# First-layer attention: scores from float32 q and k in four 32-row strips instead of bfloat16 stacks built through memory

## The chip, the core and the metric

One NeuronCore of a Trainium2 chip runs the whole program. The metric is the device time of one execution in microseconds; before the change the median of three runs is 519.8 us (519.58 to 520.38).

## The reference

Four images of 64 by 64 pixels are cut into tokens on three levels and fused to 256 tokens of 192 numbers; 128 text tokens are appended, which gives 384 tokens per batch. Two layers follow. The first is attention with 12 heads of 16 numbers and a ReLU in place of softmax, then a soft mixture of 32 experts of hidden size 768. The second is an attention with a decay mask and a feed-forward part with ternary weights. What the change touches is the first attention, for a batch `b` and a head `hd` (x is the normalized token matrix, 384 by 192):

```python
qkv = x @ W_attn + b_attn                  # 384 x 576: q, k, v of 192 each, 12 heads of 16
s   = relu((q[hd] @ k[hd].T) / sqrt(16))   # 384 x 384, queries by keys
s   = where(key <= query, s, 0)            # causal
o[hd] = s @ v[hd]                          # 384 x 16
h   = h + concat(o)
```

## The kernel before

Everything is written out by hand: `steps()` gives a list of steps, and every engine runs those of the steps that it has a function for, in the order of the list. Engines meet through semaphores. Each matmul job gets one of the eight PSUM banks in turn (`plan_banks`); `refill` makes TensorE wait until the previous job of that bank has been read out, `drained` is what the reader signals.

For one batch of the first layer: `norm` (VectorE) writes normalized tokens, `turn` (TensorE) transposes them, and ScalarE and VectorE split the result in a high and a low part (`xT_h`, `xT_l`, `xT_s`). `qkv` (L1091) makes q and k transposed, features by tokens, in three jobs of 128 features; `v` makes v, tokens by features.

Scores are bfloat16 matmuls. To keep float32 accuracy, q and k are each split in three bfloat16 parts: ScalarE writes the first (L627) and second (L619), VectorE the remainder (L904), GpSimd the third (L517). Eight products of parts are wanted, and they are summed by one matmul over 128 rows, 8 products of 16 features: `qs` and `ks` hold, for every head, the right part in every group of 16 rows. That regrouping of partitions goes through memory: SyncE writes the parts to the tensors `q_parts` and `k_parts` (L442 to L452), waits for all six writes, and reads them back as stacks with six transfers per batch (L459). The next batch's writes stand behind these reads in SyncE's list, and the first two experts' weights (L435, called at L464) behind the stacks of all four batches.

The score tile of a head is 384 keys by 384 queries with only the causal blocks: `near` holds the three diagonal blocks of 128, `far` the three others (a 128 by 256 and a 128 by 128 matmul). VectorE empties `near` with the mask (L925), ScalarE `far` with a ReLU (L639), into `att`, which has room for eight heads. `mix` (L1255) multiplies four heads' `att` with v, each head in its own strip of 32 columns of the array; `vpad` is v with 16 zero columns behind each head, 128 by 3456 floats that GpSimd clears at the start. `join` (L1266) transposes the result back, and VectorE adds it to `h` (L934). The step `attend(b, g)` makes scores of heads 4g to 4g+3 and the mix of the group before.

After the first attention come `logits`, `peak`, `weigh`, `slots` and so on for 12 tiles of 128 tokens, then the loop over 32 experts (L1325, L1331, L1341), then the second layer. L1331 is of use here: it runs 64-row matmuls in pairs, one on the upper and one on the lower 64 rows of the array.

At the start GpSimd gathers pixels with 42 indirect transfers (L494, L498, L502), and SyncE loads weights over its queue.

Of the kernel before, what the change touches and what calls it, by code (L numbers as in the profile page):

```python
# [31 lines left out]
P = 128  # L32
# [23 lines left out]
PRODUCTS = ((0, 0, 1, 3), (3, 0, 2, 3), (6, 0, 0, 2))  # L56


def steps():
# [8 lines left out]
    def attend(b, *groups):  # L68
        return [("attend", b, g) for g in groups]

    attention = [
# [5 lines left out]
        ("turn_h", 0, 0), ("turn_l", 0, 0), ("turn", 0, 0), ("norm", 0, 1), ("fuse", 3, 1), ("stats", 0, 3),  # L77
        ("qkv", 0), ("turn", 0, 1), ("stats", 0, 2), ("turn_h", 0, 1), ("turn_l", 0, 1), ("v", 0),
        ("norm", 0, 2), ("qkv", 1), *turn(0, 2), ("v", 1), ("norm", 0, 3), ("qkv", 2), ("turn", 0, 3),
        ("turn_h", 0, 3), ("v", 2), ("turn_l", 0, 3), *attend(0, 0, 1, 2), ("qkv", 3), *attend(0, 3), ("v", 3),  # L80
        ("join", 0), *attend(1, 0, 1), ("stats", 1, 0), *attend(1, 2), ("norm", 1, 0), *attend(1, 3),
        *attend(2, 0), ("join", 1), *attend(2, 1, 2), ("turn_h", 1, 0, 0), ("stats", 1, 1),
        ("turn_l", 1, 0, 0), ("turn", 1, 0, 0), *turn(1, 0, 1), *attend(2, 3), *attend(3, 0), ("norm", 1, 1),
        ("join", 2), ("logits", 0), ("peak", 0), *attend(3, 1, 2), ("weigh", 0), *attend(3, 3),
        ("stats", 1, 2), ("join", 3)]
# [45 lines left out]
def jobs_of(step):  # L131
# [23 lines left out]
    if kind == "attend":  # L155
        b, g = n
        scores = [(s, b, h) for h in range(HG * g, HG * g + HG) for s in ("near", "far")] if g < NG else []
        return scores + ([("mix", b, g - 1)] if g else [])
# [36 lines left out]
def build(nc, x0, x1, x2, idx, txt, w0, w1t, w2t, wf, tok_b, bf, interp1, interp2, ident_in, causal_in,  # L195
# [4 lines left out]
    q_dram = nc.dram_tensor("q_parts", [NB, 3, D, T], BF16).ap()  # L200
    k_dram = nc.dram_tensor("k_parts", [NB, 5, D, T], BF16).ap()

    with ExitStack() as ctx:
# [13 lines left out]
        bias_col = sb("bias_col", [P, 24])  # L217
        tokb_c, baqk_c, bqqk_c, fb1_c = (bias_col[:, 0:3], bias_col[:, 3:6], bias_col[:, 7:10],
                                         bias_col[:, 11:17])
        scale_c = bias_col[:, 17:18]  # L220
        st6 = sb("st6", [P, NB, NT, 6])
# [19 lines left out]
        def region(name, *variants):  # L241
# [3 lines left out]
            for n, variant in enumerate(variants):  # L245
# [35 lines left out]
        (prep, (sq, w0_s, w1_s, w2_s, wf_s, i1_s, i2_s), attn, (parts, resid, wa_h), moe, (eok,),  # L281
# [16 lines left out]
            [("qs", [P, 2, HEADS, T], BF16), ("ks", [P, 2, HEADS, T], BF16), ("att", [P, 2 * HG, 2, T], F32),  # L298
             ("oT", [P, NG, T], F32), ("vpad", [P, 3, NT, HEADS, 2 * HS], F32)],
            [(None, [P, SLOTS + CWT], F32), ("parts", [P, 2, 3, 3, T], BF16), ("resid", [P, 2, T], F32),  # L300
             ("wa_h", [P, 2, 3 * D], F32R)],
# [14 lines left out]
        qs, ks, att, oT, vpad = attn  # L316
        slotsT, cwT, ex, dw, cw = moe

        def raw(ap):
# [24 lines left out]
        part1_ready, resid_ready, part2_ready, parts_ready = (  # L344
            sem(n) for n in ("part1_ready", "resid_ready", "part2_ready", "parts_ready"))
        parts_out = sem("parts_out")
        stacks_in = [sem(f"stacks_in{r}") for r in range(2)]
# [50 lines left out]
        def _(sp):  # L398
# [19 lines left out]
            sp.dma_start(baqk_c, ba_qk).then_inc(attn_in, 16)  # L418
# [18 lines left out]
            for b in range(NB):  # L437


                r = b % 2  # L440
                sp.wait_ge(parts_ready, 3 * b + 1)
                sp.dma_start(q_dram[b, :, 0:P].rearrange("s p t -> p s t"), parts[:, r, 0, :, :]  # L442
                             ).then_inc(parts_out, 16)
                sp.wait_ge(parts_ready, 3 * b + 2)
                sp.dma_start(q_dram[b, :, P:D].rearrange("s p t -> p s t"), parts[0:DR, r, 1, :, :]
                             ).then_inc(parts_out, 16)
                for to, n in ((0, 3), (3, 2)):
                    sp.dma_start(k_dram[b, to:to + n, 0:DR].rearrange("s p t -> p s t"),
                                 parts[DR:P, r, 1, 0:n, :]).then_inc(parts_out, 16)
                sp.wait_ge(parts_ready, 3 * b + 3)  # L450
                for to, n in ((0, 3), (3, 2)):
                    sp.dma_start(k_dram[b, to:to + n, DR:D].rearrange("s p t -> p s t"),  # L452
                                 parts[:, r, 2, 0:n, :]).then_inc(parts_out, 16)
                sp.wait_ge(parts_out, 96 * (b + 1))
                if b >= 2:
                    await_fill(sp, ("far", b - 2, HEADS - 1))
                for slot, qp, kp, n in PRODUCTS:
                    for to, dram, part in ((qs, q_dram, qp), (ks, k_dram, kp)):
                        sp.dma_start(  # L459
                            to[HS * slot:HS * (slot + n), r, :, :],  # L460
                            dram[b, part:part + n].rearrange("s (d h) t -> (s d) h t", d=HS),
                        ).then_inc(stacks_in[r], 16)
# [113 lines left out]
        def _(act):  # L576
# [44 lines left out]
            def do_qkv(b):  # L621
                act.wait_ge(attn_in, 64)
                for m in range(3):
                    p = await_fill(act, ("qkv", b, m))
                    if b >= 2 and m == 0:
                        act.wait_ge(parts_out, 96 * (b - 1))
# [5 lines left out]
            def do_v(b):  # L632
                part2(b, 2)
# [877 lines left out]
```

## Time and profile before

| | |
|---|---|
| median of the runs | 519.8 us |
| profiled execution | 521.6 us, of which the program's span is 519.8 us |
| TensorE busy | 442.0 us (85%), 3242 matmuls |
| VectorE, ScalarE, GpSimd busy | 287.1, 192.4, 160.0 us |
| granted TensorE clock | 0.911 of full, mean |

The profiled execution lies 1.8 us above the median. Busy times are averages over stages; the first attention lies between about 76 us (first `qkv`) and 175 us (second `logits`) of the span. The chain of waits goes backward from the last instruction and names at each step what released it; a DMA on it means that every engine was waiting for that transfer or for what hung on it. The expert loop is from about 253 to 397 us, and TensorE works there without a gap.

### The profile page before, as it was taken

To read this page: it belongs to the slowest core of one execution; us is meant where nothing else is said; L and a number is where in the kernel's file an instruction comes from. 1 tells how busy PE (TensorE), PEld (TensorE's weight loads), DVE (VectorE), ACT (ScalarE), POOL (GpSimd) and SP (SyncE) were. 2 spreads that over 40 slices of the span, in tenths; PEclk is the share of its full clock that TensorE was granted. 3 is DMA by queue.
4 is the path that set the end of the run, shared out by engine and by line. 5 is a ranking of instruction groups with operands and counts; after the bars stand their busy time and mean duration, and the time that the engine had idled before them with its cause. 6 is when DMAs were issued, how large, how long until landed. Compare 5 with 4: busy or idle time off the path is not lost.

```text
span 519.8 us, 8907 instructions
## 1 busy us (share of the span) xinstructions
PE 442.0 (85%) x3242; PEld 371.8 (72%) x3242; DVE 287.1 (55%) x697; ACT 192.4 (37%) x450; POOL 160.0 (31%) x170
## 2 busy tenths in 40 slices
PE   2829968598468899999699999999998999974987
PEld 2714547477356655555489999999998999964987
DVE  0624476567256788988423333333335465688886
ACT  3011015365144335525244434443442043443432
POOL 6777614311000366757300000000000023247452
PEclk9975558889687999999899999999999999997889
DMA  7910003998893000001237777777760000000002
GB/s 235 266 18 5 5 0 104 214 198 194 220 196 156 1 1 0 1 1 58 124 111 274 274 271 270 276 270 271 274 264 0 1 1 1 1 1 1 1 23 69
DMA packets 21493, 60.45 MB, mean 116 GB/s; under 512 B 4736, under 2 KB 15152, under 8 KB 16336
## 3 DMA queue, kind: packets, MB, share of 16 engines
q1 hardware_dynamic: 20080, 59.34, 37.2%
q0 software_dynamic: 1376, 0.59, 0.7%
q8 instruction: 26, 0.43, 0.3%
q14 instruction: 11, 0.09, 0.1%
HBM read 54.03 MB, written 5.90 MB: 115 GB/s over the span
## 4 chain that ended last, share of the span: by engine, by line
PE 60%; DVE 12%; DMA 10%; POOL 6%; issue 6%; SPq 3%; ACT 3%; DVEq 0%; ACTq 0%
PE ps L1091 20%; PE ps L1341 13%; PE ps L1325 8%; DMA k_parts<-parts 7%; PE ps L1331 5%; POOL g L502 3%; PE ps L1292 3%; DMA ks<-k_parts 2%; POOL g L498 1%; PE ps L1180 1%; SPq L459 1%; PE ps L1298 1%; PE ps L1179 1%; PE ps L1193 1%; ACT q_h L699 1%
## 5 line engine op out<-in xcount | busy, mean ns | idle before, releaser
L993 DVE TENSOR_TENSOR eok<-ps,eb_s 32x192 f32 x128 | 45.3, 354 | 98.6 <-PE ps L1341 97.3
L681 ACT ACTIVATE hT<-ps,eb_s 128x128 f32<-128x128 f32 x192 | 52.9, 376 | 53.6 <-PE ps L1331 53.5
L1341 PE MATMUL ps<-ew,hT 128*128 128x192 f32 x384 | 70.7, 334 | 0.7 <-ACT hT L681 0.7
L1341 PEld LDWEIGHTS ps<-ew,hT 128*128 128x128 f32 x384 | 61.5, 190 | 4.6 <-ACT hT L681 0.9
L1325 PE MATMUL ps<-slotsT,ew 128*128 128x128 f32 x384 | 49.4, 280 | 2.5 <-DVE cwT L972 2.5
L1325 PEld LDWEIGHTS ps<-slotsT,ew 128*128 128x128 f32 x384 | 48.0, 196 | 2.9 <-issue 2.7
L561 POOL MEMSET q_l<- 64x768 f32 x1 | 0.7, 732 | 147.3 <-DVE eok L993 147.3
L527 POOL TENSOR_TENSOR dw<-ex,sm 128x512 f32<-128x512 f32 x24 | 24.6, 1048 | 46.7 <-DVE sm L963 46.7
L502 POOL DMA_INDIRECT g<-in_x,idx_s x32 | 34.6, 1080 | 9.8 <-issue 9.8
L925 DVE SCALAR_TENSOR_TENSOR att<-ps,causal 128x384 f32<-128x384 f32 x48 | 24.3, 552 | 23.1 <-PE ps L1236 21.9
L510 POOL TENSOR_TENSOR rstd<-veps,mhalf 128x3 f32<-128x3 f32 x16 | 13.8, 860 | 75.4 <-DVE veps L874 45.4
L1236 PE MATMUL ps<-qs,ks 128*128 128x128 bf16 x144 | 18.8, 248 | 19.5 <-DMA ks<-k_parts 18.4
L1091 PE MATMUL ps<-eok,cwT 128*128 128x192 f32 x192 | 32.4, 327 | 1.7 <-DVE eok L993 1.7
L1091 PEld LDWEIGHTS ps<-eok,cwT 128*128 128x128 f32 x192 | 31.1, 190 | 2.0 <-DVE eok L993 2.0
L1331 PE MATMUL ps<-slotsT,ew 64*128 64x128 f32 x384 | 30.4, 291 | 0.0
L639 ACT ACTIVATE att<-ps 128x384 f32<-128x384 f32 x48 | 20.7, 501 | 25.7 <-PE ps L1241 24.1
L1236 PEld LDWEIGHTS ps<-qs,ks 128*128 128x128 bf16 x144 | 11.9, 113 | 22.9 <-issue 20.4
L1331 PEld LDWEIGHTS ps<-slotsT,ew 64*128 64x128 f32 x384 | 24.3, 189 | 4.0 <-issue 0.2
L1193 PE MATMUL ps<-ident,xn 128*128 128x128 f32 (+1 forms) x96 | 15.3, 295 | 12.7 <-DVE xn L880 11.4
L1292 PE MATMUL ps<-dw,xn 128*128 128x512 f32 x48 | 23.8, 614 | 1.4 <-POOL dw L527 1.4
L532 POOL TENSOR_TENSOR cw<-ex,sm 128x1024 f32<-128x1024 f32 x12 | 22.9, 1912 | 1.0
L1193 PEld LDWEIGHTS ps<-ident,xn 128*128 128x128 f32 (+1 forms) x96 | 11.4, 136 | 15.4 <-DVE xn L880 12.4
(210 smaller groups left out, 992.7 us busy)
## 6 DMA issues: line engine op xcount, KB each, us to landing
ew<-in_ew SPq DMA_DIRECT2D x32, 1152.0 KB, 5.2
qs<-q_parts SPq DMA_DIRECT2D x8, 432.0 KB, 7.3
ks<-k_parts SPq DMA_DIRECT2D x8, 432.0 KB, 8.8
q_parts<-parts SPq DMA_DIRECT2D x4, 288.0 KB, 11.6
k_parts<-parts SPq DMA_DIRECT2D x4, 288.0 KB, 10.7
qs<-q_parts SPq DMA_DIRECT2D x4, 288.0 KB, 11.4
ks<-k_parts SPq DMA_DIRECT2D x4, 288.0 KB, 12.0
phi_s<-in_phi SPq DMA_DIRECT2D x1, 1024.0 KB, 5.2
```

Of the source, the lines that this page charges most:

```text
L502: pool.indirect_dma_start(g0[:, j // GP, j % GP, :, :].rearrange("p b f -> p (b f)"), None, x0, bass.IndirectOffsetOnAxis(ap=idx_s[:, j:j ...
L527: pool.tensor_tensor(dw[:, r, some, :], ex[:, r, some, :], sm[:, r, 3, some].unsqueeze(2).to_broadcast([P, 16, NS]), ALU.mult).then_inc(dw ...
L681: inst = act.activation(hT[:, j % 2, P * m:P * m + P], ps[2 * (j % 2) + m // 3][:, P * (m % 3):P * (m % 3) + P], ACT.Gelu, bias=eb1_s[:, b ...
L925: drained(dve.scalar_tensor_tensor(out=att[:, hd % (2 * HG), 0, :], in0=p[:, 0:T], scalar=0.0, in1=causal[:, :, :].rearrange("p a q -> p ( ...
L993: inst = dve.tensor_tensor(eok[NS * j:NS * j + NS, bass.ds(it, 1), b, :].rearrange("p k d -> p (k d)"), ps[4 + j % 2][NS * b:NS * b + NS, ...
L1091: mm = pe.matmul(o, lhsT, rhs, start=(n == 0), stop=(n == len(pairs) - 1))
L1193: mm = pe.transpose(p[0:n, P * t:P * t + P], xn[:, b % 2, t, first:first + n], ident[:, :])
L1236: mm = pe.matmul(p[:, P * t:P * t + P], ks[:, r, hd, P * t:P * t + P], qs[:, r, hd, P * t:P * t + P], start=True, stop=True)
L1292: mm = pe.matmul(p[:, :], xn[:, b % 2, t, 0:P], weights[v], start=start, stop=stop)
L1325: pe.matmul(o[m], low_s[j][:, P * m:P * m + P], slotsT[:, 0, e, :, :].rearrange("p b s -> p (b s)"), start=(m % 3 == 0), stop=False, skip_ ...
L1331: mm = pe.matmul(o[3 * v + i], high_s[j][rows, P * i:P * i + P], slotsT[rows, 1, e, :, :].rearrange("p b s -> p (b s)"), start=False, stop ...
L1341: mm = pe.matmul(ps[4 + e % 2][:, 0:D], hT[:, e % 2, P * m:P * m + P], ew2_s[e % RING][:, m, :], start=(m == 0), stop=(m == NC - 1))
```

## The change

`qs`, `ks`, `parts`, `resid`, the two memory tensors, all their transfers and the functions that fill them are gone. Instead q and k stay on the chip as float32 (`q_s`, `k_s`), features on partitions, and a strip of 32 rows holds the 16 features of two heads. A matmul of a strip contracts over both heads' features, so k is stored twice: once with the other head's rows zeroed, once with this head's (multiplied by 0 or 1 columns, `which_c`). `q_s[:, r, 0]` holds heads 0 to 7 in the order of `SHARED`, `q_s[:, r, 1]` heads 8 to 11 twice; `k_s[:, r, 0]` and `[:, r, 1]` are the two masked copies for heads 0 to 7, `[:, r, 2]` that for heads 8 to 11. `scores(b, g)` then runs four heads from the four strips one after the other for each block, with float32 operands; the four heads write to four banks. `mix` is as before but reads v at 16-column steps with 32 columns' width (the upper 16 result rows are not used), so that the padded v and most of its clearing go. The step `attend` is split into `scores`, `mix` and `qkv_out`, and the steps of the four batches are interleaved anew: `qkv`, `v` and the transposes of batch b+1 stand between the score groups of batch b. SyncE's list loses everything between the start's loads and the experts' loads.

```diff
-PRODUCTS = ((0, 0, 1, 3), (3, 0, 2, 3), (6, 0, 0, 2))
+SHARED = [0, 4, 1, 5, 2, 6, 3, 7]
+LAST = [8, 10, 9, 11]
+VW = D + HS
...
+    def attend(b):
+        more = b + 1 < NB
+        return [
+            ("scores", b, 0), *([("mix", b - 1, NG - 1)] if b else []),
+            *(turn(0, b + 1) if 0 < b and more else []), *early[b],
+            ("scores", b, 1), ("mix", b, 0), *([("join", b - 1)] if b else []),
+            *([("qkv", b + 1), ("qkv_out", b + 1)] if more else []), *middle[b],
+            ("scores", b, 2), ("mix", b, 1), *([("v", b + 1)] if more else []), *late[b]]
+    early = [[("norm", 0, 2), ("stats", 0, 3)], [], [("norm", 1, 0)], turn(1, 0, 0)]
+    middle = [[], [("norm", 0, 3)], [("stats", 1, 1)], turn(1, 0, 1)]
+    late = [[], [("stats", 1, 0)], [], [("norm", 1, 1), ("logits", 0), ("peak", 0)]]
...
-            [("qs", [P, 2, HEADS, T], BF16), ("ks", [P, 2, HEADS, T], BF16), ("att", [P, 2 * HG, 2, T], F32),
-             ("oT", [P, NG, T], F32), ("vpad", [P, 3, NT, HEADS, 2 * HS], F32)],
+            [("q_s", [P, 2, 2, T], F32), ("k_s", [P, 2, NG, T], F32), ("att", [P, 2 * HG, 2, T], F32),
+             ("oT", [P, NG, T], F32), (None, [P, 4568], F32), ("v_s", [P, 3, NT, VW], F32)],
...
-            for b in range(NB):
-                r = b % 2
-                sp.wait_ge(parts_ready, 3 * b + 1)
-                sp.dma_start(q_dram[b, :, 0:P].rearrange("s p t -> p s t"), parts[:, r, 0, :, :]
-                             ).then_inc(parts_out, 16)
...
-                sp.wait_ge(parts_out, 96 * (b + 1))
...
             for j in range(RING // 2):
                 load_expert(j, j)
...
-            pool.memset(vpad, 0.0).then_inc(cleared, 1)
+            pool.memset(v_s[:, :, :, D:VW], 0.0).then_inc(cleared, 1)
...
# ScalarE
+            def do_qkv_out(b):
+                act.wait_ge(attn_in, 64)
+                r = b % 2
+                p = await_fill(act, ("qkv", b, 0))
+                drained(act.activation(q_s[:, r, 0, :], p[:, 0:T], ACT.Identity, bias=baqk_c[:, 0:1]), ("qkv", b, 0))
+                p = await_fill(act, ("qkv", b, 1))
+                queries, keys = slice(0, DR), slice(DR, P)
+                for n, to in enumerate((queries, keys)):
+                    act.activation(q_s[to, r, 1, :], p[queries, 0:T], ACT.Identity, bias=baqk_c[queries, 1:2])
+                    inst = act.activation(k_s[to, r, 2, :], p[keys, 0:T], ACT.Identity,
+                                          bias=some_bias_c[keys, n:n + 1], scale=which_c[keys, n:n + 1])
+                drained(inst, ("qkv", b, 1))
...
# VectorE
+            def do_qkv_out(b):
+                dve.wait_ge(attn_in, 64)
+                p = await_fill(dve, ("qkv", b, 2))
+                for n in range(2):
+                    inst = dve.tensor_scalar(k_s[:, b % 2, n, :], p[:, 0:T], baqk_c[:, 2:3], which_c[:, n:n + 1],
+                                             ALU.add, ALU.mult)
+                drained(inst, ("qkv", b, 2))
...
# TensorE
+            def do_scores(b, g):
+                r = b % 2
+                if g == 0:
+                    for m in range(3):
+                        await_drain(pe, ("qkv", b, m))
+                heads = [(HG * g + i, slice(32 * i, 32 * i + 32)) for i in range(HG)]
+                at = 1 if g == 2 else 0
+                for kind, spans in (("near", ((0, 0, P, 0), (1, P, P, P), (2, 2 * P, P, 2 * P))),
+                                    ("far", ((0, P, 2 * P, 0), (1, 2 * P, P, 2 * P)))):
+                    banks = [refill(pe, (kind, b, hd)) for hd, _ in heads]
+                    for n, (kt, src, width, dst) in enumerate(spans):
+                        for p, (hd, rows) in zip(banks, heads):
+                            mm = pe.matmul(p[:, dst:dst + width], k_s[rows, r, g, P * kt:P * kt + P],
+                                           q_s[rows, r, at, src:src + width], start=True, stop=True,
+                                           skip_group_check=True)
+                            if n == len(spans) - 1:
+                                filled(mm, (kind, b, hd))
```

The first place is TensorE at the first scores of batch 0. In the program before, the first score matmul stands behind the semaphore `stacks_in0` of the read-back transfers, and one head follows the other, each with its own two banks:

```order
L1091 MATMUL ps<-wa_l,xT_s 128x192
L1236 MATMUL ps<-qs,ks 128x128 [waits stacks_in0,bank_drained1,bank_drained2,bank_drained0,bank_drained7]
L1236 MATMUL ps<-qs,ks 128x128 x2
L1240 MATMUL ps<-qs,ks 128x256 [waits bank_drained3]
L1241 MATMUL ps<-qs,ks 128x128
L1236 MATMUL ps<-qs,ks 128x128 [waits bank_drained4]
```

In the changed program (L1046 is the same projection, L1192 the scores, L1213 the mix) four heads start together, and all four banks of `near`, then all four of `far`, have to be empty first:

```order
L1046 MATMUL ps<-wa_l,xT_s 128x192
L1192 MATMUL ps<-q_s,k_s 128x128 [waits bank_drained3,bank_drained2,bank_drained4,bank_drained5]
L1192 MATMUL ps<-q_s,k_s 128x128 x11
L1192 MATMUL ps<-q_s,k_s 128x256 [waits bank_drained0,bank_drained1,bank_drained7,bank_drained6]
L1192 MATMUL ps<-q_s,k_s 128x256 x3
L1192 MATMUL ps<-q_s,k_s 128x128 x4
L1192 MATMUL ps<-q_s,k_s 128x128 [waits bank_drained4,bank_drained5,bank_drained3,bank_drained2]
```

The wait for the transfers is gone, and the last row is already the next group of heads, which waits for the same four banks that the first `near` filled.

The second place is SyncE behind the loads at the start. Before, from the last load to the first read-back:

```order
L431 DMA eb_s<-in_eb 32x1536 x4
L442 DMA q_parts<-parts 128x3x384
L445 DMA q_parts<-parts 64x3x384
L448 DMA k_parts<-parts 64x3x384
L448 DMA k_parts<-parts 64x2x384
L452 DMA k_parts<-parts 128x3x384
L452 DMA k_parts<-parts 128x2x384
L459 DMA qs<-q_parts 48x4608
L459 DMA ks<-k_parts 48x4608
```

In the changed program:

```order
L429 DMA bias_row<-in_fb 128x192
L430 DMA decay<-in_decay 128x384
L432 DMA eb_s<-in_eb 128x192
L434 DMA eb_s<-in_eb 32x1536 x4
L438 DMA ew<-in_ew 128x2304 x4
```

The experts' loads have moved up to the loads of the start; the first two of these four have nothing to wait for, the other two wait for the last `logits` as before.

## Rows read from the trace of the kernel before

**Rows 1.** Chain of waits in order of time, first and last of four transfers: start, us, what.
```profile
95.27 10.98 DMA k_parts<-parts
...
144.21 12.28 DMA ks<-k_parts
```

**Rows 2.** Groups by line: busy us, mean ns, idle before and its releasers.
```profile
L1236 PE MATMUL ps<-qs,ks 128*128 128x128 bf16 x144 | 18.8, 248 | 19.5 <-DMA ks<-k_parts 18.4 <-DVE ex L949 0.9
```

**Rows 3.** Windows: length, busy us (count) of PE, PEld, DVE, ACT, POOL, clock, DMA share, GB/s.
```profile
40.00:60.00 20.00, 19.23 (x39) 9.89 (x38) 8.87 (x18) 2.58 (x2) 15.73 (x16) 0.50 0.07 6
...
107.00:124.00 17.00, 15.09 (x231) 12.71 (x229) 9.61 (x22) 9.54 (x23) 2.71 (x3) 1.00 0.94 211
```

**Rows 4.** Windows of TensorE in the expert loop: length, busy us (count), clock, DMA share, GB/s.
```profile
292.18:293.61 1.43, 1.43 (x14) 1.00 0.63 142
293.61:294.48 0.87, 0.87 (x14) 1.00 0.40 106
```

**Rows 5.** Timeline of TensorE within 293.62 to 293.70 us: the pair that runs there.
```profile
293.61 0.38 PE L1331 MATMUL ps<-slotsT,ew 64*128 64x128 f32 x2
```

**Rows 6.** Timeline of TensorE: three score matmuls, a mix, first and last of `qkv`, a join.
```profile
121.81 0.33 PE L1236 MATMUL ps<-qs,ks 128*128 128x128 bf16 x3
122.14 0.33 PE L1236 MATMUL ps<-qs,ks 128*128 128x128 bf16 x3
124.40 1.51 PE L1255 MATMUL ps<-att,vpad 128*32 128x128 f32 x40
92.60 0.41 PE L1091 MATMUL ps<-xT_h,wa_h 128*128 128x384 f32 x1 [0.55 <-DVE xT_s L892]
95.10 0.34 PE L1091 MATMUL ps<-xT_s,wa_l 128*128 128x384 f32 x1
173.23 1.18 PE L1266 MATMUL ps<-ident,oT 128*128 128x128 f32 x9 [0.80 <-ACT oT L645]
```

**Rows 7.** Timeline of VectorE: four near tiles, and the tail of the first attention.
```profile
163.79 0.69 DVE L942 TENSOR_REDUCE sm<-ps 128x16 f32<-128x512 f32 x1 [0.47 <-PE ps L1091]
168.55 1.95 DVE L925 SCALAR_TENSOR_TENSOR att<-ps,causal 128x384 f32<-128x384 f32 x4 [0.58 <-PE ps L1236]
170.42 1.21 DVE L961 TENSOR_REDUCE sm<-ex 128x32 f32<-128x1024 f32 x1
172.28 0.88 DVE L862 BATCH_NORM_STATS2 st<-h 128x6 f32<-128x192 f32 x3
174.35 0.87 DVE L934 TENSOR_TENSOR h<-ps,h 128x192 f32<-128x192 f32 x3
```

**Rows 8.** Groups by line and shape, 84 to 172 us, VectorE: a transpose's low part.
```profile
L890 DVE TENSOR_TENSOR xT_l<-ps,xT_h 128x384 fp32r<-128x384 f32 x4 | 2.2, 551 | 0.4 <-ACT xT_h L613 0.4
```

**Rows 9.** The same for ScalarE: a pass over a `qkv` bank.
```profile
L627 ACT ACTIVATE parts<-ps,bias_col 128x384 bf16<-128x384 f32 x9 | 5.2, 579 | 8.2 <-PE ps L1091 6.2 <-issue 2.0
```

**Rows 10.** Chain of waits from the start: gathers, and where the first `qkv` begins.
```profile
23.30 0.95 POOL g L502
24.55 1.67 POOL g L502
26.53 2.25 POOL g L502
36.65 2.26 DMA g<-in_x,idx_s
76.15 3.50 PE ps L1091 x10
```

**Rows 11.** A window while the first loads run (columns as in Rows 3).
```profile
20.00:22.00 2.00, 0.65 (x4) 0.65 (x5) 1.47 (x3) 0.00 (x0) 1.44 (x2) 1.00 1.09 331
```

**Rows 12.** DMA issues: operation, count, KB each, us to landing.
```profile
ew<-in_ew SPq DMA_DIRECT2D x32, 1152.0 KB, 5.2
```

**Rows 13.** Timeline of TensorE: the second `logits`, first matmul.
```profile
175.01 0.50 PE L1091 MATMUL ps<-phi_h,xT_h 128*128 128x512 f32 x1 [0.61 <-DVE h L934]
```

**Rows 14.** Timeline of ScalarE: the exponentials of the first tile of tokens.
```profile
166.20 1.04 ACT L652 ACTIVATE ex<-ex 128x1024 f32<-128x1024 f32 x1
```

More of the change, by code:

```diff
@@ L154, in jobs_of @@
         return [(kind, *n, t) for t in range(NT)]
-    if kind == "attend":
+    if kind == "scores":
         b, g = n
-        scores = [(s, b, h) for h in range(HG * g, HG * g + HG) for s in ("near", "far")] if g < NG else []
-        return scores + ([("mix", b, g - 1)] if g else [])
+        heads = range(HG * g, HG * g + HG)
+        return [("near", b, hd) for hd in heads] + [("far", b, hd) for hd in heads]
+    if kind == "mix":
+        return [step]
     if kind == "join":
@@ L562, in do_key_pad @@
                 pool.wait_ge(key_pad, 1)
[L564 removed]
+            table = {"stats": do_stats, "weigh": do_weigh, "v3": do_v3, "score": do_score,
                      "hidden": do_hidden}
@@ new lines, in do_qkv_out, with do_mix @@
+                drained(inst, ("qkv", b, 1))
+            def do_scores(b, g):
+                for hd in range(HG * g, HG * g + HG):
+                    p = await_fill(act, ("far", b, hd))
+                    drained(act.activation(att[:, hd % HG + HG * ((NG * b + g) % 2), 1, :], p[:, 0:T], ACT.Relu,
+                                           scale=float(HS) ** -0.5), ("far", b, hd))
+            def do_mix(b, g):
+                p = await_fill(act, ("mix", b, g))
+                if g == 0 and b:
+                    await_fill(act, ("join", b - 1, NT - 1))
+                drained(act.copy(oT[:, g, :], p[:, 0:T]), ("mix", b, g))
@@ L1243, in do_attend @@
[L1243 to L1258 removed]
+                for hd in heads:
+                    await_drain(pe, ("near", b, hd))
+                    await_drain(pe, ("far", b, hd))
@@ new lines, in do_mix @@
+                p = refill(pe, job)
+                spans = [(0, 0, 0, P, 0), (0, 1, 0, 2 * P, P), (1, 0, P, P, P), (1, 1, 2 * P, P, 2 * P),
+                         (2, 0, 2 * P, P, 2 * P)]
+                for n, (kt, far, src, width, dst) in enumerate(spans):
+                    for i, hd in enumerate(heads):
+                        mm = pe.matmul(p[32 * i:32 * i + 32, dst:dst + width],
+                                       v_s[:, b % 3, kt, HS * hd:HS * hd + 2 * HS],
+                                       att[:, i + HG * ((NG * b + g) % 2), far, src:src + width],
+                                       start=(n == 0), stop=(n == len(spans) - 1), skip_group_check=True)
@@ L1260, in do_join @@
+                filled(mm, job)
             def do_join(b):
@@ L1414, in _ @@
                      "fine": do_fine, "own": do_own, "blend": do_blend, "fuse": do_fuse, "turn": do_turn,
-                     "qkv": do_qkv, "attend": do_attend, "join": do_join, "logits": do_logits,
+                     "qkv": do_qkv, "scores": do_scores, "mix": do_mix, "join": do_join, "logits": do_logits,
                      "slots": do_slots, "shares": do_shares, "v": do_v, "v3": do_v3, "combine": do_combine,
```

158 lines of the change are left out of this document (31 added, 127 removed).

## Prediction

> **What bounds the kernel now.** I read the chain of waits first, in order of time. Through the first attention it is not an engine: four transfers of 10.8 to 12.3 us each, about one per batch, stand one behind the other between 95 and 157 us, the first and the last in [rows 1]. Together they are 46 us. They are the two legs of the stacks: parts out to memory, stacks back. The groups by line say the same from TensorE's side: the scores waited 18.4 us in all for `ks<-k_parts` [rows 2]. The windows by stage show that this is no TensorE limit: in a stretch without such a wait it was busy 15.09 of 17 us at full clock [rows 3]. Behind the attention the second `logits` begins at 175.01 us [rows 13], and from there on both programs run the same list, so I ask how much earlier that matmul starts.
>
> **What goes.** All 12 stack transfers of a batch, the third parts on GpSimd and nine passes a batch over q and k. With them goes every wait for memory between the first `qkv` at 76.15 us [rows 10] and the second `logits`. What is late next has to be found from the engines' sums.
>
> **The scores on TensorE.** A head needs 768 score columns: 128 five times, one of them doubled. Each float32 matmul is two passes in the trace, and twelve 128-column passes took 1.43 us one after the other in the expert loop [rows 4], 0.119 us each. A group of four heads has 48 such passes. If all four strips run at once, that is 12 steps, 1.43 us; in pairs 24, 2.9 us; one after the other 48, 5.7 us. A bfloat16 head took 0.33 us, a group 1.3 us [rows 6]. So the change has between nothing and 4.4 us a group to pay, 12 groups, 1 to 53 us.
>
> Which one? Two strips of 64 rows did run together: the timeline has two passes of L1331 that start at the same time [rows 5], and the twelve took 0.87 us where full-height ones took 1.43 [rows 4]. Their weights were loaded side by side too, or the pair could not have kept that pace. Four strips of columns ran together in the mix, which has the same 768 columns per head and the same 40 passes: 1.51 us [rows 6]. Four strips of rows are in neither. I take 1.55 us, next to the mix, and keep 2.9 and 5.7 for the range.
>
> The Trainium skill has a rule against the change: in "TensorE: Matmul & The Clock Gate", section "LDWEIGHTS (loading the stationary operand)", a weight load costs by its columns, not its rows, so a 32 by 128 load is as long as a full one, 128/1.2 = 107 ns. Forty such loads one behind the other would be 4.3 us a group, an estimate from that page. The pair in [rows 5] does not bear out that loads of different rows queue. The same page, section "Measured speedup vs the span model", gives 3.07 times for four row strips; 5.7/3.07 would be 1.9 us.
>
> **The round of a batch.** TensorE in batches 1 and 2: scores 3 x 1.55; mixes 3 x 1.51; six transposes 0.8 (two thirds of a join's 1.18); a join 1.18; `qkv` from 92.60 to 95.10 plus one pass, 2.7; `v`, the same count of half the columns, 1.6 (estimate between half and two thirds) [rows 6]. Sum 15.5 us. VectorE: 12 near tiles at 1.95/4, 5.9; two low parts at 0.55, 1.1 [rows 8]; k under two masks, two passes like a near tile, 1.0; `v` and join 0.9 each; a normalization, three tiles of the same width, 0.9; statistics from 172.28 to 174.35, 2.1 [rows 7]. Sum 12.8 us. ScalarE does 12 far tiles, three mix copies, two transposes and five passes for q and k; at 0.58 at most for each of the 22 [rows 9] it stays under 12.8. So TensorE sets the pace, but not alone: eight banks are exactly one group of scores, and what VectorE has not emptied holds the next job.
>
> I walk these waits with the durations above. Batch 0: the second group comes right behind the first and waits for statistics and all four near tiles, 2.6; the mix waits for a normalization, statistics and one near tile, 1.3; the third group's far part waits for the two k passes, 1.2: 5 us with the first `qkv`'s small ones rounded off. Batch 1: far behind the low parts 1.2, far behind k 0.5, mix behind a normalization 0.9: 2.6. Batch 2: the same with statistics twice in front of near tiles, 3.9. Batch 3: 3, by the two before. All of it lies between 0 and 6 a batch.
>
> **The start.** SyncE now issues two expert loads right behind the first loads. They are 2 x 1152 KB [rows 12], at 331 GB/s [rows 11] 7.1 us more in which GpSimd's gathers share the engines. The gathers are on the chain: a regular one is 0.95 us, two that met the last large loads were 1.67 and 2.25, 2.0 us lost [rows 10]. So 0 to 7.1 us; I take 2.5, since the experts' rows are as large as the largest of those loads. The last gather on the chain moves from 36.65 to 39.15, and the first `qkv` from 76.15 to 78.65 [rows 10].
>
> The Trainium skill, "DMA: Bandwidth & Descriptors", section "Queues, rings and completion order", says that a DMA engine takes turns between queues packet by packet. By that rule neither queue starves the other; the stretched gathers agree, since they came through, only later.
>
> **The sum.** First `qkv` 78.65; first scores 7.5 later (ten passes took 3.50 at half clock in part [rows 10], five more, transposes, `v`, and the low parts that hold its banks): 86.1. Batch 0 has no earlier mix, transposes or join: 12.0 + 5 = 17, to 103.1. Batch 1 15.5 + 2.6, to 121.2. Batch 2 15.5 + 3.9, to 140.6. Batch 3 up to the first `logits`: 11.2 + 3, to 154.8, and `logits` ten matmuls at 0.23, 157.2. From the end of `logits` to the second one it was 163.79 to 175.01, 11.2 us, with two groups of near tiles (2 x 1.95) in between [rows 7, 13]. Those now lie ahead; the exponentials that they covered come into the chain, 1.04 and a little [rows 14]: 9.0, and the second `logits` at 166.2. That is 8.8 us earlier than 175.0.
>
> The profiled execution took 521.6 us, 1.8 above the median; it would take 512.8. Against the median of 519.8 the same 8.8 us give 511.0.
>
> **The rivals.**
> - *VectorE keeps up and the loads cost little.* If waits are a third of my 14.5 us and the start loses 0.5: 511 - 9.5 - 2 = 499.5. For it: the four heads' banks empty one by one while TensorE works on. Against: the order in which VectorE has statistics ahead of near tiles. 0.15.
> - *Strips run only in pairs.* 2.9 instead of 1.55 in 12 groups is 16 us more, of which some 7 fill waits: 520, about no change. For it: [rows 5] shows two, not four. Against: the mix's four. 0.09.
> - *Slower: the strips, or their weight loads, take turns.* Place: the 12 score groups. Price: 5.7 a group, 50 us more, 12 of them in waits that vanish: 549. It decides from about 2.9 us a group on, where the 8.8 us and the filled waits are used up. The Trainium skill's page on TensorE above, by its load rule alone, would give 4.3 us a group; with the same working, 12 x 2.75 - 12, that is 532. 0.05.
> - *The clock falls.* From 40 to 60 us TensorE was busy 19.23 of 20 us and was still granted only 0.50 [rows 3], 1.2 GHz, on small float32 matmuls of 64 rows and less. If the 32-row strips were taken the same way, only scores, mixes and transposes between them, some 10 us a batch, would double: +35 less the waits, about 536. Against: the 64-row pairs ran at 1.00 [rows 4], and together the strips fill the array. 0.04.
> - *The gathers lose all 7.1 us:* 515.6. 0.08.
>
> **How the numbers follow.** My forecast has 0.57, with 505 to 517 as its own range (start 0 to 5, waits 10 to 20). The remaining 0.02 is for what I do not see. A difference under 0.2% cannot be told from none. Faster: 0.57 + 0.15 + 0.08 + half of the pairs' 0.09 + 0.01 = 0.86; same 0.02; slower 0.12. For 8 in 10 the range takes the first rival's edge and the gathers: 500 to 519; the pairs' upper half, turns and clock stay out, 0.15 with the tail below.
>
> **What would show it.** Right: no DMA on the chain between the first `qkv` and `logits`; score groups of about 1.5 us; four passes that start together; near tiles as what TensorE waits for; the clock at 1.0 there; the first `qkv` at 77 to 80 us; the second `logits` near 166. Wrong: groups of 2.9 us or more, a granted clock near 0.5 in the attention, or a first `qkv` past 82.

## The result, and the profile after

The changed kernel took 506.4 us (median of 505.08, 507.25, 505.46 and 510.73). Beside the kernel before, on the same chip, the ratio is 0.974, with a 95% interval of 0.971 to 0.978. The forecast was 511.0, the range 500 to 519. The profiled execution took 505.1 us with a span of 503.3, against 521.6 and 519.8 before. It is the fastest of the four runs, and the profiled execution before was 1.8 us above its median, so the profiles lie 16.5 us apart where the medians lie 13.4.

The chain of waits from the page, its shares by engine, is the shortest summary:

```profile
PE 68%; DVE 14%; POOL 6%; issue 6%; ACT 5%; DMA 1%; DVEq 0%; ACTq 0%
```

DMA had 10% of the chain before; the four stack transfers of [rows 1] are gone. What stands between the first `qkv` and the third group of batch 0's scores is now engine work, in order of time (start, us, what):

```profile
73.11 3.56 PE ps L1046 x10
76.69 0.58 ACT q_s L594
77.28 0.67 ACT k_s L595
...
82.20 1.94 DVE att L880 x4
...
91.78 0.68 ACT k_s L595
...
92.80 0.94 PE ps L1192 x16
```

The scores' group by line, against [rows 2] (busy us, mean ns of one, idle before them and its releasers):

```profile
L1192 PE MATMUL ps<-q_s,k_s 32*128 32x128 f32 (+1 forms) x480 | 21.2, 306 | 8.4 <-ACT k_s L595 3.3 <-DVE att L880 1.8 <-DVE xT_l L854 1.4
```

Their idle time fell from 19.5 to 8.4 us and their busy time rose from 18.8 to 21.2. The largest wait of TensorE in the attention beside these is the mix's for the near tiles, in the table of waits (us in total, times, longest):

```profile
PE ps L1213 <- DVE att L880: 2.7, 4, 1.0
```

The timeline of TensorE shows one group of four heads, 40 passes, in one piece, and the tail:

```profile
80.91 1.60 PE L1192 MATMUL ps<-q_s,k_s 32*128 32x128 f32 x40 [1.00 <-DVE xT_l L854]
...
154.08 1.17 PE L1225 MATMUL ps<-ident,oT 128*128 128x128 f32 x9 [2.67 <-ACT oT L609]
158.10 0.79 PE L1046 MATMUL ps<-phi_h,xT_h 128*128 128x512 f32 x1 [2.84 <-DVE h L889]
```

The second `logits` starts at 158.10 us, 16.9 before the one in [rows 13]. By windows (columns as in [rows 3]): a stretch of the start; then batches 0, 1 and 2, each from its first scores to those of the next, and batch 3 up to the first `logits`; last the second `logits`.

```profile
46.00:49.40 3.40, 3.40 (x15) 2.12 (x14) 1.57 (x3) 1.65 (x1) 2.48 (x4) 1.00 0.05 4
...
80.91:96.95 16.04, 12.56 (x230) 10.92 (x230) 10.44 (x30) 8.83 (x19) 1.70 (x2) 1.00 0.01 2
96.95:114.81 17.86, 16.03 (x287) 13.72 (x286) 11.08 (x25) 10.15 (x22) 0.00 (x0) 1.00 0.01 3
114.81:134.87 20.06, 16.12 (x287) 13.79 (x286) 13.86 (x41) 10.26 (x22) 1.70 (x2) 1.00 0.01 2
134.87:147.45 12.58, 11.61 (x257) 9.40 (x256) 8.71 (x20) 6.47 (x16) 0.00 (x0) 1.00 0.01 3
...
155.20:162.00 6.80, 3.96 (x10) 3.13 (x10) 3.68 (x13) 0.00 (x0) 5.14 (x5) 0.50 0.00 0
```

Three things are to be seen. In the attention TensorE is busy 56.3 of 66.5 us at full clock, so it sets the pace for the most part. From 46.0 to 49.4 us it was granted the full clock once, where [rows 3] has 0.50 throughout. And the second `logits` ran at half clock, behind 2.67 and 2.84 us of idle time: it took 4.4 us where before it took 2.6.

The gathers at the start, in the chain of waits, to be held against [rows 10]:

```profile
24.50 1.67 POOL g L479
26.48 2.25 POOL g L479
...
36.61 2.16 DMA g<-in_x,idx_s
```

They did not move, although the two early expert loads kept the DMA engines at 0.97 from 28 to 30 us and 0.86 from 30 to 34, where before they were at 0.06 and 0.07:

```profile
28.00:30.00 2.00, 1.06 (x7) 0.59 (x5) 1.24 (x1) 1.07 (x3) 1.70 (x2) 1.00 0.97 302
30.00:34.00 4.00, 0.00 (x0) 0.00 (x0) 0.00 (x0) 0.00 (x0) 2.89 (x4) 0.79 0.86 334
```

### The profile page after: what moved, and what is told of

Its sections match the earlier page's. It is cut to its first block, busy times and chain, and to the rows that moved or that the text cites. A ratio compares the mean times of both kernels' runs of the same rounds, so it can differ in the third digit from the quotient of the medians.

```text
span 503.3 us, 9346 instructions
## 1 busy us (share of the span) xinstructions
PE 438.6 (87%) x3482; PEld 368.9 (73%) x3482; DVE 281.9 (56%) x693; ACT 192.6 (38%) x446; POOL 145.6 (29%) x158
## 4 chain that ended last, share of the span: by engine, by line
PE 68%; DVE 14%; POOL 6%; issue 6%; ACT 5%; DMA 1%; DVEq 0%; ACTq 0%
PE ps L1046 24%; PE ps L1300 14%; PE ps L1284 8%; PE ps L1290 5%; POOL g L479 3%; PE ps L1251 3%; PE ps L1213 3%; PE ps L1192 2%; PE ps L1148 2%; POOL g L475 1%; PE ps L1257 1%; DVE st L826 1%; PE ps L1135 1%; DVE xn L844 1%; PE ps L1134 1%
## 5 line engine op out<-in xcount | busy, mean ns | idle before, releaser
L1284 PE MATMUL ps<-slotsT,ew 128*128 128x128 f32 x384 | 48.2, 275 | 2.5 <-DVE cwT L927 2.5
L1284 PEld LDWEIGHTS ps<-slotsT,ew 128*128 128x128 f32 x384 | 46.9, 192 | 2.8 <-issue 2.7
L1046 PE MATMUL ps<-eok,cwT 128*128 128x192 f32 x192 | 32.4, 327 | 1.7 <-DVE eok L948 1.7
L1046 PEld LDWEIGHTS ps<-eok,cwT 128*128 128x128 f32 x192 | 31.1, 190 | 2.0 <-DVE eok L948 2.0
L1192 PE MATMUL ps<-q_s,k_s 32*128 32x128 f32 (+1 forms) x480 | 21.2, 306 | 8.4 <-ACT k_s L595 3.3
L1192 PEld LDWEIGHTS ps<-q_s,k_s 32*128 32x128 f32 x480 | 17.8, 185 | 11.7 <-issue 11.3
L1148 PEld LDWEIGHTS ps<-ident,xn 128*128 128x128 f32 (+1 forms) x96 | 11.5, 139 | 14.2 <-DVE xn L844 10.8
```

Of the source, the lines that this page charges most:

```text
L1046: mm = pe.matmul(o, lhsT, rhs, start=(n == 0), stop=(n == len(pairs) - 1))
L1148: mm = pe.transpose(p[0:n, P * t:P * t + P], xn[:, b % 2, t, first:first + n], ident[:, :])
L1192: mm = pe.matmul(p[:, dst:dst + width], k_s[rows, r, g, P * kt:P * kt + P], q_s[rows, r, at, src:src + width], start=True, stop=True, skip ...
L1284: pe.matmul(o[m], low_s[j][:, P * m:P * m + P], slotsT[:, 0, e, :, :].rearrange("p b s -> p (b s)"), start=(m % 3 == 0), stop=False, skip_ ...
```

## The experiments

All times are medians; where a ratio is given it is to the kernel before, run beside it.

**Are the four strips the reason for the short group?** Three kernels take that apart. The first goes head by head:

```diff
-                    for n, (kt, src, width, dst) in enumerate(spans):
-                        for p, (hd, rows) in zip(banks, heads):
+                    for p, (hd, rows) in zip(banks, heads):
+                        for n, (kt, src, width, dst) in enumerate(spans):
```

> The scores' inner loop goes head by head instead of span by span, so passes of one 32-row strip follow each other; the same passes and the same data. Theory: strips overlap because neighbouring passes in the program lie in different strips, and TensorE takes its passes in order. Then a whole group goes from 1.60 us to the 5.7 us of 48 steps of 0.119 us; 12 groups are 49 us more, some 12 of them in waits that vanish: about 540 us. Rival: TensorE looks ahead far enough to run strips beside each other in any order: the group stays at 1.6 us and the time at 506 us.

Measured: 510.2 us, ratio 0.981 (0.978 to 0.984). The second interleaves heads 0 and 1, then 2 and 3:

```diff
-                    for n, (kt, src, width, dst) in enumerate(spans):
-                        for p, (hd, rows) in zip(banks, heads):
+                    for n, (kt, src, width, dst), i in ((n, s, i) for half in (0, 2) for n, s in enumerate(spans)
+                                                        for i in (half, half + 1)):
+                        for p, (hd, rows) in ((banks[i], heads[i]),):
```

> Heads 0 and 1 are interleaved, then heads 2 and 3, so at most two strips stand next to each other; the same passes. Theory (four strips run at once): a group takes 24 steps of 0.119 us, 2.9 us instead of 1.60; 12 groups are 15.6 us, some 6 to 8 of them in waits for VectorE that vanish: 513 to 516 us. Rival (two strips at a time is all that is had already): no change, 506 us, group 1.6 us.

Measured: 506.6 us, ratio 0.976 (0.970 to 0.982). In the third all heads of a group read the same rows:

```diff
-                heads = [(HG * g + i, slice(32 * i, 32 * i + 32)) for i in range(HG)]
+                heads = [(HG * g + i, slice(0, 32)) for i in range(HG)]
```

> All four heads of a group read q and k from rows 0 to 31, so their passes lie in one strip of TensorE's rows; same passes, same order (the scores are those of another head, only the time is read). Theory (the group is short because four strips work beside each other; in the changed kernel's trace four passes start within 0.02 us, and the next four 0.112 us later): 48 steps of 0.112 us, a group of 5.4 us instead of 1.60, 12 groups 45 us more, some 15 of them in waits that vanish: 530 to 545 us. Rival (passes follow each other this fast wherever their rows lie): the group stays near 1.6 to 2.6 us, 506 to 511 us.

Measured: 584.3 and 593.7 us; the trace is that of the second. The group's time in the three, the first two from the timeline of TensorE:

```profile
85.01 2.55 PE L1192 MATMUL ps<-q_s,k_s 32*128 32x128 f32 x40 [1.01 <-DVE xT_l L854]
```
```profile
81.20 1.93 PE L1193 MATMUL ps<-q_s,k_s 32*128 32x128 f32 x40 [1.00 <-DVE xT_l L854]
```

and of the third the chain of waits, with the windows over the first two groups and over a later one under it:

```profile
81.01 18.64 PE ps L1192 x80
...
159.71 5.49 PE ps L1192 x40
```
```profile
81.00:99.70 18.70, 18.69 (x84) 16.96 (x88) 6.81 (x22) 3.07 (x8) 1.70 (x2) 0.56 0.00 1
...
159.71:165.20 5.49, 5.49 (x44) 5.12 (x48) 3.74 (x13) 0.63 (x2) 0.85 (x1) 1.00 0.00 0
```

In one strip, and with the full clock (the group at 159.71), the 48 steps take 5.49 us, 0.114 each: that is the price of strips that take turns, and the forecast's 5.7 was near it. So the four strips are worth 5.49/1.60, 3.4 times. But the order costs much less than I thought: head by head is 2.55 and not 5.7, in pairs 1.93 and not 2.9. Since one strip alone takes 5.49, passes of the next head must run beside those of the head in front, although the program names them later; the trace does not say which pass is whose. My theory that only neighbours in the program overlap fell.

What a longer group costs is also seen here. The scores' group by line, head by head:

```profile
L1192 PE MATMUL ps<-q_s,k_s 32*128 32x128 f32 (+1 forms) x480 | 31.8, 308 | 2.5 <-DVE xT_l L854 1.0 <-DVE att L880 0.8 <-ACT oT L609 0.4
```

That is 10.6 us more work (31.8 for 21.2), and the median rose by 3.9. The scores' idle time fell from 8.4 to 2.5 us, and the mix's from 2.9 to 1.2: 7.6 us went into waits.

The one strip brought a second thing. From 81.0 to 99.7 us TensorE was busy 18.69 of 18.70 us and was granted 0.56. Later groups of that kernel, with other work between them, were granted from 0.50 to 1.00. The same passes in four strips kept 1.00 through all four batches.

**What slows the gathers?** First the loads are moved:

```diff
+            await_fill(sp, ("mix", NB - 1, NG - 1))
             for j in range(RING // 2):
                 load_expert(j, j)
```

> SyncE issues the two expert loads only when the last mix's bank is filled, behind the attention's work, instead of at the start. Theory of the prediction (large loads slow GpSimd's gathers): the gathers at 24 and 26 us go from 1.67 and 2.25 us towards 0.95, and the first qkv starts up to 2.5 us earlier: 504 us. Rival (what slows the gathers is not the loads): the gathers keep 1.67 and 2.25 us, the first qkv stays at 73 us or wherever its clock puts it, and the time is 506 us; if the first expert is then late, some us more.

Measured: 507.2 us, ratio 0.973 (0.970 to 0.977): no change. The two gathers kept their times:

```profile
24.59 1.69 POOL g L480
26.57 2.25 POOL g L480
```

The loads are cleared. Next, VectorE's work at that time is moved. In the changed kernel it is this, from the timeline of VectorE:

```profile
24.31 1.02 DVE L761 TENSOR_SCALAR neg<-fw_s,nhalf 128x1536 f32<-128x1536 f32 x1
25.25 0.81 DVE L762 TENSOR_SCALAR neg<-fw_s,nhalf 128x1152 f32<-128x1152 f32 x1
26.09 1.82 DVE L764 SCALAR_TENSOR_TENSOR tern<-fw_s,half,neg 128x1536 fp32r<-128x1536 f32 x1
27.83 1.41 DVE L766 SCALAR_TENSOR_TENSOR tern<-fw_s,half,neg 128x1152 fp32r<-128x1152 f32 x1
```

```diff
-        ("abs_sums",), ("phi_norms",), ("gamma",), ("coarse",), ("ternary",), ("fine", 0), ("own", 0), ("phi",),
+        ("abs_sums",), ("phi_norms",), ("gamma",), ("coarse",), ("limits",), ("fine", 0), ("own", 0), ("ternary",), ("phi",),
```

(`limits` holds the three small operations that stood at the head of `ternary`.)

> VectorE's four large passes of the ternary weights (24.3 to 29.2 us) stand behind fine and own instead of ahead of them; the loads stay where they are. Theory: the gathers at 24.5, 26.5 and 29.0 us take 1.67, 2.25 and 1.02 us because VectorE's large passes run beside them: those gathers go back to 0.95, others beside the moved passes grow, and if these are fewer the last gather on the chain lands up to 2.0 us earlier, 504 us. Rival (the loads slow them): the gathers at the same times keep 1.67 and 2.25 us and the time stays at 506 us.

Measured: 506.2 us, ratio 0.974 (0.970 to 0.978). The chain of waits has the gathers:

```profile
24.67 0.94 POOL g L479
25.92 0.94 POOL g L479
...
39.65 2.48 POOL g L479
42.43 1.55 POOL g L479
```

The long gathers went with the four passes, which now run from 39.58 to 44.5 us. So VectorE's large passes over on-chip memory stretch GpSimd's gathers, the loads do not. The Trainium skill has this in "SBUF — State Buffer", section "SBUF: two separate sides": GpSimd writes the descriptors of its own DMAs, and while VectorE runs an operation in a mode with two ports it is locked out of a port pair that the two share. The durations agree, 0.94 us alone and up to 2.48 beside these passes; whether the passes run in that mode, and whether the ports are what holds the gathers, no run here shows. No time was won, because the gathers of the second half now end the wait there instead. A third placement puts the passes between `early_stats`:

```diff
+        ... ("early_stats", 0), ("early_stats", 1), ("ternary",), ("early_stats", 2), ("early_stats", 3), ("fine", 1) ...
```

> From the changed kernel: VectorE's four large ternary passes stand between the second and third early_stats, at some 52 to 57 us, where VectorE was half idle, instead of at 24 us. Theory (VectorE's large passes stretch GpSimd's gathers, and TensorE's blends wait for the first sixteen): all but the last few gathers take 0.94 us, the last gather that the blends wait for lands 2.0 us earlier, at 36.8 instead of 38.8 us, and the first qkv starts up to 2.0 us earlier: 504.5 us. Rival (behind the blends the ternary passes delay VectorE's part of the second layer of blends, or gathers there stretch instead): the first qkv stays within 0.5 us and the time at 506.

Measured: 507.4 us, ratio 0.977 (0.974 to 0.981). The gathers before the blends are clean, but the last one lands later behind its issue (start, us to landing):

```profile
34.56 3.21 DMA g<-in_x,idx_s
```

It starts 2.0 us earlier than at 36.61, but takes 3.21 us instead of 2.16, so it lands 1.0 earlier. The early loads may be the cause: from 34 to 36 us the DMA engines were still busy 0.77 there, and 0.15 in the changed kernel. That is not shown, since no run has the late passes without the early loads. The first `qkv` starts at 72.69 instead of 73.11: the four passes, from 54.5 to 59.4 us, stand in front of VectorE's part of the second blends. The rival had it right.

**Are the moved expert loads a part of the gain?** The kernel before with that edit alone:

```diff
+            for j in range(RING // 2):
+                load_expert(j, j)
             for b in range(NB):
```

> The kernel before, with only the two expert loads issued ahead of the stacks as the changed kernel has them; the stacks stay. Theory (the gain is the stacks' legs, the loads give nothing): 518 to 520 us, since the loads only shared the engines with the last stack's 12.28 us, about 1.5 us over the other stacks' legs. Rival (the moved loads are a part of the gain of their own): 516 us or less. The theory that early loads slow GpSimd's gathers would have it 2.5 us slower at the start, 521 to 522 us.

Measured: 520.1 us against 520.0, ratio 0.9995 (0.998 to 1.001). Nothing: the gain is not the loads'. That it is the stacks' is read from the chain of waits, which has lost their four transfers. The split passes that went with them and the new order of the steps were changed at once, and no run parts their shares. The last stack transfer still took 12.79 us, with the loads gone from beside it, so its 12.28 in [rows 1] was not their doing.

**Where is the next wait?** The scores of the third group wait 3.3 us for ScalarE's k passes. So VectorE takes q's first block:

```diff
-                drained(act.activation(q_s[:, r, 0, :], p[:, 0:T], ACT.Identity, bias=baqk_c[:, 0:1]), ("qkv", b, 0))
+                drained(dve.tensor_scalar(q_s[:, b % 2, 0, :], p[:, 0:T], baqk_c[:, 0:1], None, ALU.add), ("qkv", b, 0))
...
-                for m in range(3):
+                for m in (1, 0, 2) if kind == "qkv" else range(3):
```

> From the changed kernel: VectorE instead of ScalarE takes q's first block out of its bank, and TensorE fills that block second. Theory (the scores of the third group wait 3.3 us in all for ScalarE's k passes, which stand behind q's): these waits shrink by about 0.5 us in each batch and the time falls by 1.5 to 2 us, to about 504.5. Rival (VectorE is as late as ScalarE, so the wait goes to its near tiles): the scores wait as long for VectorE and the time stays at 506, or rises by up to 1 us.

Measured: 507.6 us, ratio 0.976 (0.973 to 0.979): the rival. The table of waits (us in total, times, longest) shows the wait under another name:

```profile
PE ps L1213 <- DVE att L880: 3.5, 5, 1.1
...
PE ps L1192 <- DVE k_s L864: 1.7, 3, 0.6
```

3.3 us for ScalarE became 1.7 for VectorE, and the mix's wait for near tiles grew from 2.7 to 3.5.

The tail offers more. There the last join waits behind exponentials on ScalarE, and the `logits` after it runs at half clock. So mix and join are moved ahead, and the join gets banks of its own:

```diff
-    late = [..., [("norm", 1, 1), ("logits", 0), ("peak", 0)]]
+    late = [..., [("norm", 1, 1), ("logits", 0), ("mix", 3, NG - 1), ("peak", 0), ("join", 3)]]
...
-        *attend(3), ("mix", 3, NG - 1), ("weigh", 0), ("stats", 1, 2), ("join", 3)]
+        *attend(3), ("weigh", 0), ("stats", 1, 2)]
...
+            elif j[0] == "join" and j[1] == NB - 1:
+                bank, turn = 5 + j[2], turn + 1
```

> From the changed kernel: the last mix and the last join move ahead of the near tiles' peak and the exponentials on the lists, and the join gets banks 5 to 7. Theory: the last join waited 2.67 us for ScalarE's copy behind exponentials, and the second logits ran at half clock (4.37 instead of 2.4 us) because TensorE had stood idle before it; both go, the second logits starts near 153.3 instead of 158.1 us and the time falls by 3 to 6 us, to 501 to 503. Rival (what stands behind the join, VectorE's statistics and the exponentials, sets the second logits): it starts at 156 or later and the time stays within 1 us of 506.

Measured: 503.1 us (502.8 to 504.6), ratio 0.968 (0.965 to 0.972). Every run is under the changed kernel's fastest. The timeline of TensorE:

```profile
154.52 1.17 PE L1226 MATMUL ps<-ident,oT 128*128 128x128 f32 x9 [0.80 <-ACT oT L610]
155.45 0.48 PE L1047 MATMUL ps<-phi_h,xT_h 128*128 128x512 f32 x1
...
159.67 2.13 PE L1252 MATMUL ps<-dw,xn 128*128 128x512 f32 x4 [1.66 <-POOL dw L497]
```

The second `logits` begins at 155.45, not at the 153.3 of the theory, and its matmuls are at full clock again. Counted from the first `qkv`, which began at 73.64 here, its end comes 5.0 us earlier than in the changed kernel, but the end of the program only 2.7: the slots now wait 1.66 us for GpSimd's shares. I took the place of the join on the lists for the reason, and moved it behind `weigh`:

```diff
-        *attend(3), ("mix", 3, NG - 1), ("weigh", 0), ("stats", 1, 2), ("join", 3)]
+        *attend(3), ("weigh", 0), ("join", 3), ("stats", 1, 2)]
```

> From the changed kernel: the last mix moves ahead of the peak, the last join behind weigh but ahead of the statistics, with banks 5 to 7. In the kernel that put the join ahead of weigh too, the second logits came at 155.45 us, but TensorE then waited 1.66 us for weigh's shares. Theory: the second logits starts near 155 us at full clock and that wait goes: 500.5 to 502 us. Rival (ScalarE's exponentials then hold the join again): second logits at 157 or later, 505 us.

Measured: 503.6 us (502.1 to 507.1), ratio 0.967 (0.964 to 0.970). The wait stayed at 1.68, so that theory fell. The second `logits` began at 157.71, 81.2 us behind the first `qkv` (which came late here, at 76.51) against 81.8 in the kernel with the join first, so the rival does not hold either. The timeline of ScalarE in the kernel with the join first shows why:

```profile
153.78 0.48 ACT L610 COPY oT<-ps 128x384 f32<-128x384 f32 x1 [3.47 <-PE ps L1214]
154.28 1.28 ACT L615 ACT_TABLE_LOAD   x1
155.58 0.32 ACT L615 ACTIVATE sm<-sm,tot 128x32 f32<-128x32 f32 x1
```

The copy belongs to the mix and not to the join; in both kernels it stands ahead of the exponentials, and behind it comes a table load of 1.28 us. In the changed kernel that load (at 148.05) lay inside a wait of ScalarE. So the load is brought forward:

```diff
+        warm = sb("warm", [P, 1])
...
             def do_mix(b, g):
+                if (b, g) == (NB - 1, NG - 1):
+                    act.activation(warm[:, :], baqk_c[:, 0:1], ACT.Exp)
                 p = await_fill(act, ("mix", b, g))
```

> From the kernel with the join first: ScalarE makes one exponential of a single column ahead of the last mix's copy, in the 3.47 us in which it waits for that mix, and nothing uses it. Theory (the wait of 1.66 us for GpSimd's shares comes from ScalarE's table load of 1.28 us, which lay in a wait in the changed kernel and which the moved copy put between itself and the exponentials): the load goes into the 3.47 us, the exponentials start near 154.3 instead of 155.6 us, TensorE's wait shrinks to about 0.4 us and the time falls by 1.3 us, to about 501.8. Rival (the table is loaded again behind the copy, or the shares are late for VectorE's sake): the wait stays at 1.6 us and the time at 503.

Measured: 502.7 us (501.9 to 504.6), ratio 0.968 (0.965 to 0.971). The load went into the wait, from 148.30 to 149.58, and no second one came. TensorE's wait halved:

```profile
PE ps L1255 <- POOL dw L498: 0.8, 1, 0.8
```

The chain of waits now has VectorE's three passes for the join (1.01 us) between the exponentials and `weigh`'s sums, which is about what is left. In the time the 0.9 us cannot be told from the kernel with the join first. Last, the join behind `weigh` and the late ternary passes together:

> Both edits, the late ternary passes and the join behind weigh. Theory (they lie in different stretches, so they add): 499 to 500.5 us. Rival (an earlier first qkv is eaten by the waits for VectorE in the attention): as the join alone, 501 to 502 us.

Measured: 502.0 us (501.2 to 505.6), ratio 0.967 (0.963 to 0.971). It is the lowest median, but its ratio is that of the join behind `weigh` alone; the rival's 501 to 502 us is what came, and that the two edits add is not shown.

**The clock of the blends.** No kernel was made for it, but the profiles side by side show it. In some, the blends from about 46 us on run at full clock for one stretch, and in others not, whatever was edited. Two rows of the chain of waits, of the changed kernel and then of the one with late loads:

```profile
46.90 0.52 PE ps L1135 x2
```
```profile
47.88 0.93 PE ps L1136 x2
```

The clock column does not tell the two apart. The same window as above, of the kernel with late loads, also reads 1.00, with 8 matmuls in it instead of 15:

```profile
46.00:49.40 3.40, 3.40 (x8) 1.65 (x7) 1.84 (x3) 1.10 (x1) 2.49 (x4) 1.00 0.06 4
```

Their durations, 0.93 us for a pair, are those of the kernel before, where the column reads 0.50. So I go by the durations.

The changed kernel and eleven variants of it make twelve profiles. In nine the stretch is there, and the first `qkv` begins between 72.69 and 73.64 us; in three (heads in turn, late loads, join behind `weigh`) it is not, and the first `qkv` begins at 76.05, 76.26 and 76.51; in these three the column reads 1.00 all the way from 20 to 72 us. The kernel before was profiled without it, at 76.15; with only its loads moved it had it, and began at 74.38. As far as these show, it does not follow the edits, and it is worth 3 us among the twelve. The changed kernel's own runs fit that: those of 505.1 and 505.5 us have a mean clock of 0.936, as its profile, and those of 507.3 and 510.7 have 0.980, as the profiles with late loads and with the join behind `weigh`. But no program was profiled both ways, so it is not shown.

## Why the prediction was right, and where it was not

The forecast of the profiled execution was 512.8 us; it took 505.1, 7.7 less. Step by step:

- **The scores: right.** 1.55 us a group was forecast, 1.60 came, and 1.89 to 1.96 where a wait breaks the group in two. Forty loads one behind the other, each as long as the Trainium skill's "TensorE: Matmul & The Clock Gate", section "LDWEIGHTS (loading the stationary operand)", has it, would have made 4.3 us, an estimate; the trace has all forty inside the 1.60, so loads into different strips do not queue here. The order of the heads alone brings less than the rivals' prices: 1.93 in pairs for 2.9, and 2.55 in turn for 5.7. Only all heads in one strip pay nearly that, 5.49, and then the clock falls too, so that rivals three and four would have come together, at 584 or more.
- **What is late next: right.** No transfer stands between the first `qkv` and the `logits`. TensorE sets the pace and waits for the engines that empty its banks: 4.5 us for the near tiles, which the prediction named, and 3.3 for ScalarE's passes over k.
- **The round of a batch: right, a little long.** Forecast 17.0, 18.1, 19.4 and 14.2 us, measured 16.0, 17.9, 20.1 and 12.6: 66.5 instead of 68.7. TensorE's own work came out 0.4 to 0.6 us longer in each (16.03 and 16.12 for 15.5), and the waits shorter, 10.2 us in all for 14.5. Batch 0, 3.5 measured for 5, and batch 3, 1.0 for 3, make up 3.5 of that.
- **The start: wrong.** This is the step that failed: "7.1 us more in which GpSimd's gathers share the engines", of which "I take 2.5". The gathers lost nothing, the low end of my bounds. The two slow ones of [rows 10] had been slow for VectorE's sake; I had taken their nearness in time to the last large loads for a cause, without a look at what VectorE did from 24 to 29 us. The rule that I drew on there, on turns between queues (the Trainium skill's "DMA: Bandwidth & Descriptors", section "Queues, rings and completion order"), speaks of transfers. The stretched gathers did not bear it out, as I had written: what was stretched is GpSimd's issue, 0.94 to 2.48 us, with the loads and without them.
- **The blends' clock: not foreseen.** From 76.15 the first `qkv` moved to 73.11 us. The gathers gave 0.04 of that, the stretch at full clock nearly all the rest. I take it for the execution's and not for the change's, by the twelve profiles above.
- **The tail: nearly right.** 9.0 us was forecast from the end of the first `logits` to the second, 8.1 measured. That the second then ran at half clock was not foreseen, and cost 1.8 us.

These add up: -2.5 for the start, -3.0 for the clock, +0.4 up to the first scores (7.8 us for 7.5), -2.2 for the batches, -0.9 for the tail are -8.2, which is the second `logits` at 158.1 instead of 166.2. The slow `logits` takes back 1.8. The remaining 1.3 us lie behind it, where both programs run one list; the kernel before has a stretch at 0.51 from 256.9 to 260.3 us there that the changed one has not, which is up to 1.7 us. No run was made to part that.

Without the blends' clock and the remainder that is 2.5 + 2.2 + 0.9 - 0.4 - 1.8, so 3.4 us in this one execution. The median was 4.6 under its forecast; how these divide is not shown, since the other runs have no profile.

## What to carry to other kernels

Before a load is named as what slows a gather that GpSimd issues, look at what VectorE does in the same microseconds; here the slowness moved with VectorE's large passes and not with the loads. Where several engines pace a stage in turn, more work on one of them moves the end by a part of it only, here by 3.9 us for 10.6. When a long wait is taken out, look at what it had hidden: a table load, and the clock of the piece of TensorE's work behind the next idle time.

## What was not expected of the hardware

- Passes of different 32-row strips overlap even when the program lists them strip by strip: 40 passes in 2.55 us, where one strip alone needs 5.49, both at full clock.
- A busy TensorE is not a fast one: with every pass in one strip it was busy 18.69 of 18.70 us and granted 0.56 in the first two groups, with four strips it was granted 1.00 while busy 56.3 of 66.5 us.
- A table load of ScalarE, 1.28 us, could be put into a wait by one exponential of a single column made ahead of time; the copy after it did not undo it.
- A gather issued by GpSimd went from 0.94 to 2.48 us beside VectorE passes of 128 x 1152 to 1536 elements, and stayed at 0.94 beside 334 GB/s of loads.
- The granted clock of a profile can read 1.00 where the matmuls run as at 0.50: 8 in 3.40 us, where 15 ran in another profile with the same reading.
